# A gated cross-attention and spiking feed-forward kernel: the second layer norm folded into centred weights and a factor on y, the residual add as one VectorE operation, and a new order of the steps

## The chip, the cores and the metric

One core of a Trainium2 chip runs the whole kernel. The metric is the device time of one execution in microseconds (us), as the median of several runs. All data is float32; the products that need accuracy are made from a high and a low half of each factor (three matmuls instead of one, in the fast fp32r form).

## The reference

```python
# x, ctx: (64, 128, 256); attention over the 128 channels, 8 heads of 16; feed-forward over the 256 columns
def layernorm(x): return (x - mean(x, -1)) / sqrt(var(x, -1) + 1e-5)
q = rope(heads(Wq @ layernorm(x) + bq)); k = rope(heads(Wk @ ctx + bk)); v = heads(Wv @ ctx + bv)
attn = Wo @ (softmax(q @ k.T / 4) @ v) + bo
x = x + tanh(g_xattn) * attn
y = (relu(layernorm(x) @ W_fc.T) ** 2) @ W_proj.T          # 256 -> 1024 -> 256
mem = 0; for 5 steps: mem = 0.9 * mem + y - (mem > 1); spikes += (mem > 1)
out = x + tanh(g_ffn) * spikes / 5
```

The number of spikes depends on y alone, so the kernel counts the thresholds that y exceeds (five comparisons).

## The kernel before

**Units.** The 64 batches are worked on in 32 units of two (`NB = 2`). Every tile is 128 partitions by 512 columns, two batches side by side. Each engine has its own instruction stream, a loop over iterations i with a body of 64 slots. `SCHEDULE` (lines 87 to 101) gives every step a slot; `due` (line 104) turns it into the unit: a step written with `ahead` a and slot s runs, in iteration i, for unit i + a - s // 64 at place s % 64 of that engine. So the table is an order written out by hand for PE, VectorE (DVE), ScalarE (ACT), GpSimd (POOL) and the DMA queue of SyncE (SP). Engines wait for one another with semaphores only; within an engine nothing is overtaken, so a step that waits holds up all that stand behind it.

**The steps of a unit.** `stats1`, `norm1` (DVE, line 581) and `rs1` (POOL, line 367) make the first layer norm; `xn_high`, `xn_low`, `ctx_high`, `ctx_low` split its result and ctx in halves. `q`, `k`, `v` (PE, lines 704 and 728) project them; `q_out`, `k_out`, `v_out` (ACT) copy them out of PSUM. `turned` (DVE), `scaled`, `rope` (POOL) turn q and k; `high_qk` (ACT) and `low_qk` (POOL, line 246) split them into the tile `parts`. Six transfers then spread `parts` over the tile `stack` (`stack_parts`, line 270 on, SP), three for each batch: the stack of a unit holds for each of the 8 heads q and k in 48 rows, batch 0 in partitions 0 to 47, batch 1 in 64 to 111.

**Scores.** For each head h `max` (PE, line 771) makes q times k, and `take_max` (DVE, line 630) its maxima; there is one pair of banks for it, so max h+1 waits for take_max h. `turn_max` (PE) and `max_parts` (DVE, lines 614 and 616) turn the maxima and split them, and four small transfers (`stack_max`, SP, line 334) put them under q in the stack. `score` (PE, line 785) makes the shifted scores of a head, `exp` (ACT, line 511) their exponentials; score h+1 waits for exp h, again for want of a second pair of banks. `v_product` (PE, line 802) makes the weighted sums of two heads and `u_out` copies them. `move_sums`, `move_v` (SP), `recip` (DVE), `put_sums`, `spread_sums` (SP) and `gated` (POOL) divide by the sums.

**After the attention.** `wo` (PE, line 737) makes the output product in the bank `ga`; `attn` (ACT, line 503) scales it by the gate, adds the bias and copies it; `x2` (POOL, line 404) adds the residual; `stats2` (DVE), `rs2` (POOL, lines 365 and 367) and `norm2` (DVE, line 581) make the second layer norm; `turn` (PE, line 748) transposes it, `xh` and `xl` split it. `fc` 0 to 3 (PE, line 826) are the first feed-forward product, in the banks `gb` and `ga` in turn; `relu`, `square`, `high` (ACT) and `low` (POOL, line 373) follow each. `proj` 0 to 7 (PE, line 840) are halves of the second product; `y_out` (ACT) copies y; `count` 0 to 5 (DVE, lines 591, 596, 601) count and write `fo`; `store` (SP, line 325) sends it. `ga` is shared by q, v, wo, turn and two of the fc, so each of them waits until the one before has been read.

**Which units meet.** In PE's stream the scores of unit u stand between the max steps of unit u+1. The order of one iteration before, with the unit beside a step as an offset:

```
score0 [0] proj5 6 [-3] score1 max1 [+1] proj7 turn [-2] score2 v_product0 max2 score3 fc0 score4 max3
v_product1 score5 max4 fc1 score6 max5 fc2 score7 max6 fc3 max7 proj0 1 turn_max wo v_product2 3
proj2 3 q k proj4 v max0 [of the unit after] score0
```

**What the stack waits for.** `stack_parts` of unit u+2 needs `low_qk` of that unit and score7 of unit u, as the two share one of two stacks. On SP `stack_max` of unit u+1 stands right behind, so its packets go behind those of the stack, and score0 of unit u+1 waits for them.

Of the kernel before, what the change touches and what calls it, by code (L numbers as in the profile page):

```python
# [16 lines left out]
NB = 2  # L17
# [63 lines left out]
def wait(eng, sem, value):  # L81
# [6 lines left out]
    "q": [45], "k": [50], "v": [51], "max": [55, 62, 72, 83, 89, 91, 100, 101], "turn_max": [103],  # L88
    "score": [58, 61, 67, 80, 82, 85, 90, 98], "v_product": [69, 83, 108, 108], "wo": [105],
    "turn": [64], "fc": [80, 89, 96, 100], "proj": [102, 103, 108, 108, 114, 123, 124, 126],  # L90
    "q_out": [22], "k_out": [22], "v_out": [29], "ctx_high": [60], "xn_high": [59],
    "exp": [29, 29, 39, 42, 45, 50, 53, 79], "u_out": [53, 87], "attn": [80], "xh": [35],
    "relu": [50, 53, 61, 74], "square": [50, 61, 73, 83], "high": [52, 71, 80, 84], "y_out": [40],
    "ctx_low": [52], "rs1": [34], "scaled": [21], "rope": [33], "gated": [52], "x2": [62],
    "rs2": [19], "low": [46, 58, 58, 68], "stats1": [40], "norm1": [48], "xn_low": [61],
    "turned": [2, 12], "take_max": [8, 14, 36, 41, 42, 46, 50, 52], "max_parts": [55],
    "recip": [24], "stats2": [0], "norm2": [11], "xl": [24], "count": [43, 49, 54, 56, 59, 61],
    "load_x": [12], "load_ctx": [23], "load_residual": [20], "stack": [43, 45], "stack_max": [47],
    "move_sums": [3], "move_v": [28], "put_sums": [36], "spread_sums": [39], "store": [56],
    "high_qk": [45], "low_qk": [34],  # L100
# [10 lines left out]
def build(nc, x, ctx_in, gx, gf, wq, wk, wv, wo, bq, bk, bv, bo, wfc, wproj, cos, sin, eye, out,  # L111
# [7 lines left out]
    with ctx:  # L119
# [9 lines left out]
        def sem(name):  # L129
# [5 lines left out]
        wv_sb, wo_sb = sb("wv_sb", [C, C]), sb("wo_sb", [C, C])  # L135
        eye_sb = sb("eye_sb", [128, 128])
# [19 lines left out]
        st2, mv2, ve2, rs2 = (sb("st2", [128, NB, 6]), sb("mv2", [128, NB, 2]),  # L156
                              sb("ve2", [128, NB]), sb("rs2", [128, NB]))
# [15 lines left out]
        attn = sb("attn", [128, W])  # L173
        xn2 = sb("xn2", [128, NB, T])
# [23 lines left out]
        st2_done, mv2_done, ve2_done, rs2_done, xn2_done = (  # L198
            sem(n) for n in ("st2_done", "mv2_done", "ve2_done", "rs2_done", "xn2_done"))
# [12 lines left out]
        on_done, wo_mm, attn_out, x2_done = (  # L212
            sem(n) for n in ("on_done", "wo_mm", "attn_out", "x2_done"))
# [39 lines left out]
        def _(sp):  # L253
            def once(i):

                if i == -LEAD:
# [12 lines left out]
                    sp.wait_ge(s_const, 6)  # L269
# [12 lines left out]
            def body(at):  # L282
                for s in range(SLOTS):
# [42 lines left out]
                    for b in range(NB):  # L326
                        if u := due(at, s, 2, "stack", b):
                            stack_parts(u, b)
# [15 lines left out]
        def _(pool):  # L344
# [4 lines left out]
            def once(i):  # L349

                if i == -LEAD:
                    for p in range(2):
                        nc.gpsimd.memset(vp[p][:, :, :, D:2 * D], 1.0).then_inc(s_const, 1)
                    for p in range(2):
                        pool.wait_ge(s_const, 2 + NB * p)
# [59 lines left out]
        def _(act):  # L415
            def once(i):
# [8 lines left out]
                if i == 0:  # L425
                    act.wait_ge(s_bias, 1)
# [486 lines left out]
```

## Time and profile before

| | |
|---|---|
| median of 3 runs | 1071.64 us (1068.33 to 1072.5) |
| the profiled execution | 1068.8 us, span 1067.0 us, mean granted TensorE clock 0.915 |
| PE matmuls busy | 921.7 us, 86% |
| DVE busy | 738.7 us, 69% |
| ACT busy | 676.6 us, 63% |
| POOL busy | 626.2 us, 59% |
| DMA | 106.72 MB, mean 100 GB/s |

The span runs from the first to the last instruction of the profiled execution, so its own time is 1.8 us more. A busy PE is not PE at its peak: the ends of matmuls are modelled and overlap the next one, so the cost of a step on PE is read from start to start. Waits are read in two ways: as the idle time in front of an instruction, with what ended it, and as the gap between two starts less the work in it.

### The profile page before, as it was taken

To read this page: it belongs to the slowest core of one execution; us is meant where nothing else is said; L and a number is where in the kernel's file an instruction comes from. 1 tells how busy PE (TensorE), PEld (TensorE's weight loads), DVE (VectorE), ACT (ScalarE), POOL (GpSimd) and SP (SyncE) were. 2 spreads that over 40 slices of the span, in tenths; PEclk is the share of its full clock that TensorE was granted. 3 is DMA by queue.
4 is the path that set the end of the run, shared out by engine and by line. 5 is a ranking of instruction groups with operands and counts; after the bars stand their busy time and mean duration, and the time that the engine had idled before them with its cause. 6 is when DMAs were issued, how large, how long until landed. Compare 5 with 4: busy or idle time off the path is not lost.

```text
span 1067.0 us, 21329 instructions
## 1 busy us (share of the span) xinstructions
PE 921.7 (86%) x7874; PEld 716.7 (67%) x7874; DVE 738.7 (69%) x1132; ACT 676.6 (63%) x995; POOL 626.2 (59%) x457
## 2 busy tenths in 40 slices
PE   1376799999999999989999999999989999898996
PEld 1243477777667777766777777767777777666776
DVE  5566557876777777677777777677777777765633
ACT  2143467776666676666767767576667677665763
POOL 4333366665667665566676657576666566663343
PEclk9656689999999999899999999899999999988999
DMA  5626665655666665466666655466666556566120
GB/s 159 96 52 109 107 102 86 106 102 102 108 121 113 96 104 99 94 105 121 112 117 98 105 102 110 90 120 117 117 103 99 100 101 112 105 102 93 43 52 20
DMA packets 123478, 106.72 MB, mean 100 GB/s; under 512 B 22000, under 2 KB 123120, under 8 KB 123376
## 3 DMA queue, kind: packets, MB, share of 16 engines
q1 hardware_dynamic: 123376, 105.37, 55.7%
q8 instruction: 63, 1.03, 0.5%
q14 instruction: 39, 0.32, 0.1%
HBM read 36.11 MB, written 8.91 MB: 42 GB/s over the span
## 4 chain that ended last, share of the span: by engine, by line
PE 56%; DMA 23%; DVE 7%; SPq 7%; issue 4%; ACT 2%; POOL 1%; POOLq 0%; DVEq 0%; ACTq 0%
DMA stack<-mparts 18%; PE score_banks L785 11%; PE y_bank L840 11%; PE gb L826 9%; PE ga L826 9%; PE max_banks L771 7%; PE u_bank L802 6%; SPq L334 5%; DMA stack<-parts 4%; DVE cnt L596 2%; PE ga L748 1%; DVE mx L630 1%; ACT probs L511 1%; SPq L278 1%; DVE mparts L616 1%
## 5 line engine op out<-in xcount | busy, mean ns | idle before, releaser
L630 DVE TENSOR_REDUCE mx<-max_banks 128x4 f32<-128x1024 f32 x256 | 313.7, 1225 | 195.1 <-PE max_banks L771 194.8
L511 ACT ACTIVATE probs<-score_banks 128x1024 f32<-128x1024 f32 x256 | 261.6, 1022 | 157.4 <-PE score_banks L785 152.9
L373 POOL TENSOR_TENSOR hid_lo<-hidden,hid_hi 128x512 fp32r<-128x512 f32 x128 | 187.3, 1472 | 62.5 <-ACT hid_hi L444 52.6
L771 PE MATMUL max_banks<-stack 48*128 48x256 f32 x1024 | 125.7, 326 | 69.8 <-DMA stack<-parts 57.3
L840 PE MATMUL y_bank<-wproj_hi,hid_hi 128*128 128x256 f32 x512 | 169.4, 331 | 0.7 <-POOL hid_lo L373 0.7
L840 PE MATMUL y_bank<-wproj_hi,hid_lo 128*128 128x256 f32 x512 | 154.6, 302 | 0.0
L840 PE MATMUL y_bank<-wproj_lo,hid_hi 128*128 128x256 f32 x512 | 154.2, 301 | 0.0
L785 PE MATMUL score_banks<-stack 50*128 50x256 f32 x1024 | 138.4, 352 | 16.5 <-ACT probs L511 9.6
L771 PEld LDWEIGHTS max_banks<-stack 48*128 48x128 f32 x1024 | 85.6, 204 | 99.8 <-DMA stack<-parts 63.2
L246 POOL TENSOR_TENSOR parts<-qk,parts 128x1024 fp32r<-128x1024 f32 x31 | 73.7, 2377 | 121.5 <-ACT parts L475 121.5
L802 PE MATMUL u_bank<-probs,vp 128*32 128x256 f32 x2048 | 137.6, 400 | 0.0
L840 PEld LDWEIGHTS y_bank<-wproj_hi,hid_hi 128*128 128x128 f32 x512 | 107.3, 210 | 29.7 <-issue 17.4
L785 PEld LDWEIGHTS score_banks<-stack 50*128 50x128 f32 x1024 | 85.3, 206 | 62.3 <-ACT probs L511 25.3
L596 DVE SCALAR_TENSOR_TENSOR cnt<-y_sb,cnt 128x512 f32<-128x512 f32 x128 | 126.0, 984 | 1.5
L241 POOL TENSOR_TENSOR qk<-scaled,turned 64x1024 f32<-64x1024 f32 x31 | 73.3, 2365 | 76.4 <-DVE turned L643 76.4
L840 PEld LDWEIGHTS y_bank<-wproj_hi,hid_lo 128*128 128x128 f32 x512 | 108.9, 213 | 1.1
L840 PEld LDWEIGHTS y_bank<-wproj_lo,hid_hi 128*128 128x128 f32 x512 | 108.6, 212 | 0.0
L802 PEld LDWEIGHTS u_bank<-probs,vp 128*32 128x32 f32 x2048 | 58.4, 113 | 64.3 <-ACT probs L511 21.2
L643 DVE TENSOR_TENSOR turned<-qk,sin_sb 32x1024 f32<-32x1024 f32 x64 | 79.8, 1247 | 22.0 <-issue 10.6
L386 POOL TENSOR_TENSOR ca_lo<-ca,ca_hi 128x512 fp32r<-128x512 f32 x32 | 41.0, 1281 | 86.6 <-ACT ca_hi L452 86.6
L462 ACT ACTIVATE qk<-ga,bq_sb 128x512 f32<-128x512 f32 x32 | 22.1, 690 | 106.6 <-PE ga L704 98.6
L232 POOL TENSOR_TENSOR scaled<-qk,cos_sb 64x1024 f32<-64x1024 f32 x31 | 77.0, 2482 | 20.5 <-ACT qk L462 17.3
(87 smaller groups left out, 1903.3 us busy)
## 6 DMA issues: line engine op xcount, KB each, us to landing
stack<-parts SPq DMA_DIRECT2D x192, 256.0 KB, 7.5
xa<-in_x SPq DMA_DIRECT2D x32, 256.0 KB, 3.0
ca<-in_ctx SPq DMA_DIRECT2D x32, 256.0 KB, 4.0
xr<-in_x SPq DMA_DIRECT2D x32, 256.0 KB, 3.6
oc<-usb SPq DMA_DIRECT2D x128, 64.0 KB, 2.6
rec<-scratch SPq DMA_DIRECT2D x128, 64.0 KB, 2.2
out<-fo SPq DMA_DIRECT2D x32, 256.0 KB, 6.4
stack<-mparts SPq DMA_DIRECT2D x128, 8.0 KB
```

What stands on the lines that cost most here:

```text
L232: arith.tensor_tensor(scaled[:, :, :].rearrange("p n (b t) -> p (n b) t", b=NB), qk[u.par][0:H * ROT, :, :].rearrange("p n (b t) -> p (n b ...
L246: arith.tensor_tensor(parts[:, 1:4:2, :], qk[u.par][:, :, :], parts[:, 0:4:2, :].bitcast(F32), ALU.subtract).then_inc(lo_qk_done, 1)
L373: nc.gpsimd.tensor_tensor(hid_lo[:, f, :, :], hid[f % 2], hid_hi[:, f, :, :].bitcast(F32), ALU.subtract).then_inc(lo_done, 1)
L511: nc.scalar.activation(probs[:, 2 * (h % 4):2 * (h % 4) + 2, :, :], score_banks[:, :, :].rearrange("p b (n t) -> p b n t", n=2), ACT.Exp, ...
L596: nc.vector.scalar_tensor_tensor(out=cnt[n % 2][:, :], in0=y, scalar=thresholds[n], in1=cnt[(n - 1) % 2][:, :], op0=ALU.is_gt, op1=ALU.add ...
L630: nc.vector.tensor_reduce(mx[u.par][:, :, :, h], max_banks[:, :, :].rearrange("p b (n t) -> p n b t", n=2), AX.X, ALU.max, negate=True).th ...
L643: nc.vector.tensor_tensor(turned[dst:dst + half, :, :].rearrange("p n (b t) -> p (n b) t", b=NB), qk[u.par][src:src + half, :, :].rearrang ...
L771: last = nc.tensor.matmul(max_banks[:, b, half * T:(half + 1) * T], q[rows, half * 128:half * 128 + 128], k[rows, :], start=True, stop=True)
L785: last = nc.tensor.matmul(score_banks[:, b, half * T:(half + 1) * T], k[rows, half * 128:half * 128 + 128], q[rows, :], start=True, stop=True)
L802: last = nc.tensor.matmul(u_bank[32 * j:32 * j + 32, (g % 2) * T:(g % 2 + 1) * T], vp[u.par][:, 2 * b + half, h, :], probs[:, 2 * (h % 4) ...
L826: last = nc.tensor.matmul(dst[:, half * 256:half * 256 + 256], w[:, dc, f0:f0 + 128], xx[p][:, dc, :], start=(n == 0), stop=(n == 5))
L840: last = nc.tensor.matmul(y_bank[:, b * T:(b + 1) * T], hh[:, f, half, b * C:(b + 1) * C], w[:, 2 * f + half, :], start=(f == 0 and half = ...
```

## The change

Five edits. (1) The weight Wfc has, for each output, its mean over the 256 inputs taken off, once, at the start (a product with a matrix of 1/256 on PE, two subtractions on DVE); x2 goes unnormalised through `turn`, `fc`, `relu` and `square`, and as y is of second degree in x2, `y_out` multiplies it by 1 / (var + eps), one factor for each row and batch, so it becomes two ACT operations. `norm2`, `rs2` and the tiles xn2 and rs2 go; `inverse2` (two DVE operations of 128 by 2) comes. (2) The gate of the attention goes into a copy of Wo, made once; `attn` (ACT) and `x2` (POOL) become one DVE operation that reads `ga` from PSUM. (3) `q`, `v` and `turn` now wait for x2 where they waited for attn or xn2. (4) The six transfers of the stack go with the batches in turn, in one step instead of two. (5) All slots are new. The new order of PE's iteration:

```
score0 [-1] max0 [0] fc2 [-3] score1 max1 fc3 score2 max2 v_product0 score3 max3 proj0 score4 max4
v_product1 score5 proj1 max5 score6 score7 max6 v_product2 3 max7 proj2 wo [-2] turn_max proj3
q [+2] k v [+1] proj4 turn [-2] proj5 6 7 fc0 1 [-2]
```

and of DVE's, from the last maxima of a unit on:

```
take_max7 xn_low x2 max_parts stats2 turned0 xl turned1 recip count0 take_max0 count1 count2
take_max1 count3 take_max2 3 count4 take_max4 count5 stats1 take_max5 6 inverse2 norm1
```

POOL's is scaled, rope, low0, low_qk, low1, rs1, gated, ctx_low, low2, low3; SP's is move_sums, move_v, put_sums, load_residual, load_x, spread_sums, load_ctx, store, stack, stack_max. Between exp0 and exp7 ACT has relu1, square1, exp1, high_qk, exp2, exp3, high1, exp4, exp5, u_out0, exp6, relu2.

```diff
@@ stack_parts (SP)
-            def stack_parts(u, b):
+            def stack_parts(u):
                 wait(sp, lo_qk_done, u.count(1, 1))
                 wait(sp, score_mm, u.count(PAIRS, -PAIRS))
-                cols = slice(b * T, (b + 1) * T)
                 for n, (qp, kp) in enumerate(zip(Q_PARTS, K_PARTS)):
-                    first = HALF * b + n
-                    sp.dma_start(stack[u.par][first:HALF * b + KROWS:3, :, :, :].bitcast(F32),
-                                 parts[:, qp:kp + 3:2 + kp - qp, cols].bitcast(F32)
-                                 ).then_inc(stacked[u.par], 16)
+                    for b in range(NB):
+                        first = HALF * b + n
+                        sp.dma_start(stack[u.par][first:HALF * b + KROWS:3, :, :, :].bitcast(F32),
+                                     parts[:, qp:kp + 3:2 + kp - qp, b * T:(b + 1) * T].bitcast(F32)
+                                     ).then_inc(stacked[u.par], 16)
@@ body of POOL
-                    if u := due(at, s, -1, "x2"):
...
-                        nc.gpsimd.tensor_tensor(
-                            x2[u.par][:, :, :], xr[u.par][:, :, :],
-                            attn[:, :].rearrange("p (b t) -> p b t", b=NB), ALU.add
-                        ).then_inc(x2_done, 1)
-                    if u := due(at, s, -2, "rs2"):
-                        inverse_deviation(u, mv2, ve2, rs2, mv2_done, ve2_done, rs2_done, xn2_done)
@@ body of ACT
-                        nc.scalar.activation(y_sb[:, :], y_bank[:, :], ACT.Copy).then_inc(y_out, 1)
+                        wait(act, iv2_done, u.count(1, 1))
+                        for b in range(NB):
+                            last = nc.scalar.activation(y_sb[:, b * T:(b + 1) * T], y_bank[:, b * T:(b + 1) * T],
+                                                        ACT.Copy, scale=iv2[u.par][:, b:b + 1])
+                        last.then_inc(y_out, 1)
...
-                    if u := due(at, s, -1, "attn"):
...
-                        nc.scalar.activation(attn[:, :], ga[:, :], ACT.Identity,
-                                             scale=gate_x[:, :], bias=bias_o[:, :]).then_inc(attn_out, 1)
@@ once and body of DVE
+                    nc.vector.tensor_scalar(wo_gated[:, :], wo_sb[:, :], gate_x[:, :], None, ALU.mult
+                                            ).then_inc(s_wo, 1)
...
                 if i == -1:
+                    dve.wait_ge(s_mean, 1)
+                    for n in range(2):
+                        nc.vector.tensor_tensor(wfc_sb[:, n, :], wfc_sb[:, n, :],
+                                                score_banks[:, :, :].rearrange("p n f -> p (n f)"),
+                                                ALU.subtract).then_inc(s_centred, 1)
+                    dve.wait_ge(s_centred, 2)
                     split(wfc_sb, wfc_hi, wfc_lo, 0)
...
+                    if u := due(at, s, -1, "x2"):
+                        wait(dve, wo_mm, u.count(1, 1))
+                        wait(dve, xr_in[u.par], u.pair_count(16, 16))
+                        wait(dve, fo_done, u.count(1, -1))
+                        wait(dve, xt_mm, u.count(1, -1))
+                        nc.vector.scalar_tensor_tensor(
+                            out=x2[u.par][:, :, :], in0=ga[:, :].rearrange("p (b t) -> p b t", b=NB),
+                            scalar=bias_o[:, :], in1=xr[u.par][:, :, :], op0=ALU.add, op1=ALU.add
+                        ).then_inc(x2_done, 1)
...
-                    if u := due(at, s, -2, "norm2"):
-                        wait(dve, xt_mm, u.count(1, 0))
-                        normalize(u, xn2, x2[u.par], mv2, rs2, rs2_done, xn2_done)
+                    if u := due(at, s, -2, "inverse2"):
...
+                        nc.vector.tensor_scalar(ve2[:, :], mv2[:, :, 1], EPS, None, ALU.add).then_inc(ve2_done, 1)
+                        wait(dve, ve2_done, u.count(1, 1))
+                        nc.vector.reciprocal(iv2[u.par][:, :], ve2[:, :]).then_inc(iv2_done, 1)
@@ once of PE, i == -1
+                    pe.wait_ge(s_ffn, 32)
+                    for f in range(2):
+                        for n in range(2):
+                            last = nc.tensor.matmul(score_banks[:, f, :], mean_sb[:, :],
+                                                    wfc_sb[:, n, f * 512:(f + 1) * 512],
+                                                    start=(n == 0), stop=(n == 1))
+                    last.then_inc(s_mean, 1)
+                    pe.wait_ge(s_wo, 1)
@@ steps of PE
-                wait(pe, attn_out, u.ahead(-4).count(1, 1))
+                wait(pe, x2_done, u.ahead(-4).count(1, 1))
...
-                wait(pe, attn_out, u.ahead(-3).count(1, 1))
+                wait(pe, x2_done, u.ahead(-3).count(1, 1))
...
-                nc.tensor.matmul(ga[:, :], wo_sb[:, :], on[:, :], start=True, stop=True).then_inc(wo_mm, 1)
+                nc.tensor.matmul(ga[:, :], wo_gated[:, :], on[:, :], start=True, stop=True).then_inc(wo_mm, 1)
...
-                wait(pe, xn2_done, u.count(1, 1))
+                wait(pe, x2_done, u.count(1, 1))
...
-                        last = nc.tensor.transpose(ga[:, o:o + 128], xn2[:, b, dc * 128:(dc + 1) * 128],
+                        last = nc.tensor.transpose(ga[:, o:o + 128], x2[u.par][:, b, dc * 128:(dc + 1) * 128],
```

## Rows read from the trace of the kernel before

**Rows 1.** The page: the granted clock in 40 slices of the span, in tenths.

```profile
PEclk9656689999999999899999999899999999988999
```

**Rows 2.** The timeline of PE in one period: start, duration, what, idle before.

```profile
525.88 0.50 PE L785 MATMUL score_banks<-stack 50*128 50x256 f32 x4 [0.22 <-DMA stack<-mparts]
...
539.96 0.51 PE L785 MATMUL score_banks<-stack 50*128 50x256 f32 x4
540.30 0.40 PE L771 MATMUL max_banks<-stack 48*128 48x256 f32 x4
...
545.33 1.93 PE L802 MATMUL u_bank<-probs,vp 128*32 128x256 f32 x32
...
549.53 0.50 PE L704 MATMUL ga<-xn_hi,wqk_hi 128*128 128x512 f32 x1 [0.71 <-DVE xn_lo L678]
...
551.73 1.05 PE L728 MATMUL ga<-wv_sb,ca 128*128 128x128 f32 x8
...
554.42 0.50 PE L771 MATMUL max_banks<-stack 48*128 48x256 f32 x4 [1.65 <-DMA stack<-parts]
555.16 0.50 PE L785 MATMUL score_banks<-stack 50*128 50x256 f32 x4 [0.23 <-DMA stack<-mparts]
```

**Rows 3.** The timeline of SP's queue behind that score7.

```profile
540.55 4.18 SPq L278 DMA_DIRECT2D stack<-parts  x6
545.51 2.83 SPq L334 DMA_DIRECT2D stack<-mparts  x4
```

**Rows 4.** The chain of waits in order of time: start, duration, what.

```profile
526.38 1.62 PE y_bank L840 x12
...
540.70 1.57 PE ga L826 x12
...
547.71 7.41 DMA stack<-mparts
```

**Rows 5.** Busy time by stretch, a stack in flight; last columns: clock, DMA share, GB/s.

```profile
513.00:519.00 6.00, 6.00 (x61) 4.03 (x60) 5.28 (x7) 5.28 (x9) 5.46 (x4) 1.00 1.11 157
```

**Rows 6.** The timeline of DVE and ACT behind max0 and score0.

```profile
555.04 1.23 DVE L630 TENSOR_REDUCE mx<-max_banks 128x4 f32<-128x1024 f32 x1 [1.83 <-PE max_banks L771]
555.70 1.03 ACT L511 ACTIVATE probs<-score_banks 128x1024 f32<-128x1024 f32 x1 [2.29 <-PE score_banks L785]
```

**Rows 7.** Groups by line and form: count, busy us, mean ns, idle before.

```profile
L246 POOL TENSOR_TENSOR parts<-qk,parts 128x1024 fp32r<-128x1024 f32 x31 | 73.7, 2377 | 121.5 <-ACT parts L475 121.5
...
L367 POOL TENSOR_TENSOR rs<-ve,minus_half 128x2 f32<-128x2 f32 x64 | 70.0, 1093 | 5.0
...
L404 POOL TENSOR_TENSOR x<-xr,attn 128x512 f32<-128x512 f32 x32 | 48.7, 1522 | 46.7 <-DVE fo L601 43.6 <-ACT attn L503 3.1
...
L737 PE MATMUL ga<-on,wo_sb 128*128 128x512 f32 x64 | 33.7, 609 | 0.3 <-POOL on L398 0.3
...
L503 ACT ACTIVATE attn<-ga,bias_o,gate_x 128x512 f32<-128x512 f32 x32 | 24.9, 778 | 7.6 <-PE ga L737 7.5
...
L581 DVE TENSOR_SCALAR xn<-x,mv,rs 128x256 f32<-128x256 f32 x64 | 23.7, 412 | 4.6 <-POOL rs L367 3.6
...
L663 DVE TENSOR_TENSOR xl<-ga,xh 128x512 fp32r<-128x512 f32 x32 | 22.1, 689 | 19.7 <-ACT xh L490 19.4
```

**Rows 8.** One line: all counts of 109 to 1003 us, shortest, median, longest.

```profile
L596 DVE SCALAR_TENSOR_TENSOR cnt<-y_sb,cnt x112: 682/865/1664, 173.1 to 1002.5; 128x512 f32<-128x512 f32 x112
```

**Rows 9.** The timeline: two counts of DVE beside two adds of POOL.

```profile
544.12 3.43 POOL L373 TENSOR_TENSOR hid_lo<-hidden,hid_hi 128x512 fp32r<-128x512 f32 x2
...
545.42 2.67 DVE L596 SCALAR_TENSOR_TENSOR cnt<-y_sb,cnt 128x512 f32<-128x512 f32 x2
```

**Rows 10.** The timeline of PE: first score0, last score7, last wo.

```profile
62.00 0.63 PE L785 MATMUL score_banks<-stack 50*128 50x256 f32 x4
...
1018.96 0.51 PE L785 MATMUL score_banks<-stack 50*128 50x256 f32 x4
...
1039.02 1.12 PE L737 MATMUL ga<-on,wo_sb 128*128 128x512 f32 x2 [0.26 <-POOL on L398]
```

More of the change, by code:

```diff
@@ L87 @@
 SCHEDULE = {
[L88 to L100, printed above, removed]
+    "q": [46], "k": [47], "v": [47], "max": [69, 72, 76, 79, 87, 91, 100, 107], "turn_max": [107],
+    "score": [65, 70, 74, 78, 84, 90, 91, 96], "v_product": [76, 88, 101, 103], "wo": [107],
+    "turn": [51], "fc": [59, 63, 69, 72], "proj": [83, 90, 107, 109, 111, 117, 117, 117],
+    "q_out": [13], "k_out": [15], "v_out": [17], "ctx_high": [72], "xn_high": [71],
+    "exp": [24, 29, 37, 37, 38, 43, 54, 58], "u_out": [45, 68], "xh": [17],
+    "relu": [20, 28, 57, 63], "square": [21, 28, 67, 74], "high": [23, 38, 67, 75], "y_out": [18],
+    "ctx_low": [54], "rs1": [31], "scaled": [14], "rope": [28], "gated": [43], "x2": [71],
+    "low": [29, 30, 63, 63], "stats1": [52], "norm1": [61], "xn_low": [70], "turned": [16, 17],
+    "take_max": [26, 30, 34, 36, 43, 56, 58, 65], "max_parts": [73], "recip": [18], "stats2": [9],
+    "inverse2": [59], "xl": [16], "count": [19, 26, 29, 33, 37, 46], "load_x": [27],
+    "load_ctx": [46], "load_residual": [23], "stack": [56], "stack_max": [61], "move_sums": [6],
+    "move_v": [12], "put_sums": [22], "spread_sums": [43], "store": [53], "high_qk": [37],
+    "low_qk": [30],
 }
@@ L155, in build @@
                               sb("ve1", [128, NB]), sb("rs1", [128, NB]))
-        st2, mv2, ve2, rs2 = (sb("st2", [128, NB, 6]), sb("mv2", [128, NB, 2]),
-                              sb("ve2", [128, NB]), sb("rs2", [128, NB]))
+        st2, mv2, ve2 = sb("st2", [128, NB, 6]), sb("mv2", [128, NB, 2]), sb("ve2", [128, NB])
+        iv2 = two("iv2", [128, NB])
         qk = two("qk", [128, 2, W])
@@ L197, in build @@
             sem(n) for n in ("st1_done", "mv1_done", "ve1_done", "rs1_done", "xn_done"))
-        st2_done, mv2_done, ve2_done, rs2_done, xn2_done = (
-            sem(n) for n in ("st2_done", "mv2_done", "ve2_done", "rs2_done", "xn2_done"))
+        st2_done, mv2_done, ve2_done, iv2_done = (
+            sem(n) for n in ("st2_done", "mv2_done", "ve2_done", "iv2_done"))
+        s_mean, s_centred, s_wo = sem("s_mean"), sem("s_centred"), sem("s_wo")
         q_mm, k_mm, v_mm = sem("q_mm"), sem("k_mm"), sem("v_mm")
@@ L325, in body @@
                         sp.dma_start(out_u[u.k], fo[u.par][:, :, :]).then_inc(stored[u.par], 16)
-                    for b in range(NB):
-                        if u := due(at, s, 2, "stack", b):
-                            stack_parts(u, b)
+                    if u := due(at, s, 2, "stack"):
+                        stack_parts(u)
                     if u := due(at, s, 1, "stack_max"):
@@ L499, in body @@
                             high_half(u, f)
-                    if u := due(at, s, -1, "attn"):
-                        wait(act, wo_mm, u.count(1, 1))
-                        wait(act, x2_done, u.count(1, 0))
-                        nc.scalar.activation(attn[:, :], ga[:, :], ACT.Identity,
-                                             scale=gate_x[:, :], bias=bias_o[:, :]).then_inc(attn_out, 1)
                     for h in range(PAIRS):
@@ L736, in project_out @@
                 wait(pe, v_out, u.ahead(2).count(1, 1))
-                nc.tensor.matmul(ga[:, :], wo_sb[:, :], on[:, :], start=True, stop=True).then_inc(wo_mm, 1)
+                nc.tensor.matmul(ga[:, :], wo_gated[:, :], on[:, :], start=True, stop=True).then_inc(wo_mm, 1)
             def turn(u):
-                wait(pe, xn2_done, u.count(1, 1))
+                wait(pe, x2_done, u.count(1, 1))
                 wait(pe, v_out, u.ahead(3).count(1, 1))
-                wait(pe, attn_out, u.count(1, 1))
                 wait(pe, relu_done, u.ahead(-1).count(FCH, FCH))
```

29 lines of the change are left out of this document (15 added, 14 removed).

## The prediction

> **What bounds the kernel now.** I read the page first for its shares and its clock, then the chain of waits in order of time, then the timelines of PE, SP, DVE and ACT over one period at full clock. The page alone would mislead: PE is busy 86% of the span, yet it is not what ends last in half of each period. The period is 29.28 us, from score0 at 525.88 to score0 at 555.16 [rows 2]. I cut it at score7. The **score stretch**, score0 to score7, takes 14.08 us and PE works through nearly all of it. The **gap stretch**, score7 (539.96) to the next score0, takes 15.20 us and holds 0.71 + 1.65 + 0.23 = 2.59 us in which PE stands idle [rows 2]. The idle time ends with transfers: the six of the stack start 0.59 us after score7, are issued in 4.18 us, and the four of the maxima behind them land 7.41 us after the last was issued, exactly when score0 starts [rows 3, 4]. While they run all 16 DMA engines are busy (share 1.11) [rows 5]. So the loop is score stretch (PE) plus stack transfer (DMA): 14.08 + 15.20.
>
> Over the run, score0 of unit 0 stands at 62.00 and score7 of unit 31 at 1018.96 [rows 10]: 31 periods of (956.96 - 14.08) / 31 = 30.4 us. The 1.1 us above 29.28 I put down to the slices in which the granted clock is 0.8 or less of full, which stand mostly at the start and are scattered behind it [rows 1]. That is an inference, since no row separates the two.
>
> **The fold.** Per unit it removes attn, 0.78 us of ACT, the add of POOL, 1.52, the second rs, 1.09, and 2 x 0.41 of normalising on DVE [rows 7]. It adds x2 on DVE. No such operation is in the trace. Bounds: 0.69 (xl reads the same bank with one tensor beside it) and 0.98 (no saving over a slowed count); I take 0.85, between xl [rows 7] and the median count of 0.865, which is the same form of instruction [rows 8]. inverse2 is two operations on 2 columns; I allow 0.1 to 0.4 us with the waits, 0.25. DVE thus gets 0.82 lighter and 1.1 heavier: it is not relieved. ACT and POOL were not on the path, so their savings cost and give nothing in the steady state. y_out in two halves costs ACT some 0.2 more, hidden before relu0, which waits for fc0. What the fold buys is latency from wo to turn: 0.78 + 1.52 + 1.09 + 0.82 plus statistics, against 0.85. That is what lets the order put turn, fc0 and fc1 ahead of score0.
>
> **The order, gap stretch.** PE's work in it was 15.20 - 2.59 = 12.6. Out go fc3 (1.57), proj0 and 1 (1.62) and max0 (0.4): 3.6. In come proj5 to 7 (three halves of 1.62, 2.4), turn (half of the eight matmuls of v, 0.5) and fc0, fc1 (3.1): 6.0 [rows 2, 4]. Work: 15.0. New waits: q needs x2. Counted from score7: score and max 0.34 each, two v_products 1.93, so max7 starts at 2.6; its maxima come 0.62 later and take 1.23 [rows 2, 6], to 4.45; xn_low 0.69, x2 0.85, to 6.0; PE arrives at 5.7 (proj2, wo, turn_max, proj3): 0.3. v needs q_out and has only k in front of it now, where k and proj4 filled the 2.20 from q to v [rows 2]: 0.3. Together 15.6, less 0.1 as six halves of proj in a row lose fewer changes: **15.5**. The DMA side of the same stretch stays at 15.20 at most, so PE, not the transfer, ends this stretch, and the 2.59 of idling are filled.
>
> **The batches in turn.** The first half of the transfer moves 157 GB/s with the last loads in it [rows 5]. If two transfers to different halves of the partitions ran side by side, the 12 us that the engines are busy could fall to 6; if not, nothing is gained. I take 0.6 us, and it is worth nothing to the sum, since 15.20 is below 15.5 already. It only adds margin. The Trainium skill (SBUF — State Buffer, section Door 1: The DMA port swizzle) says that two concurrent DMAs, at partition 0 and at 64, were only 6% faster than one, as they serialize; by that the transfer would be shortened by some 0.7 us, an estimate. No run here shows it yet.
>
> **SP's queue.** store and load_ctx now stand ahead of the stack, where the DMA engines were idle; move_sums and move_v come right behind stack_max and so behind the stack's packets. recip needs those sums, and stands before count0 and take_max0 on DVE. The maxima land 15.2 after score7, the sums I put at the same 15.2, recip and count0 take 0.8 more: 16.0. take_max0 is wanted at 15.5 + 0.34 + 0.62 = 16.4. So it is hidden by 0.4 us; without that cover each us late is a us of period.
>
> **The order, score stretch.** Work: 14.08 - 0.3 (small gaps) - 6.0 + 3.6 = 11.4. New waits: score7 has nothing but exp6 between it and score6, so 0.54 from score to exp, 1.03 of exp and 0.1 back, 1.67 where the step takes 0.43 [rows 2, 6]: 1.2. From max3 to max4 there is max 0.34, proj0 0.8 and score 0.34, 1.5 us, against 0.5 + 1.23 + 0.05 for the maxima: 0.3. DVE fills the rest: take_max0 to 4 and four counts of 0.865 [rows 6, 8] need 5 x 1.23 + 3.5 = 9.6 of the 9.5 us there: 0.3. Together **13.2**, bounds 12.8 (counts at their shortest, 0.68) and 13.7.
>
> **The sum.** 15.5 + 13.2 = 28.7 against 29.28: -0.58, times 31 is -18 us. Where the clock falls, a PE that waited for DMA lost nothing in a tenth of its time; that cover is gone: a tenth of 1.1 us, times 31, +3. The start: four products with the mean matrix, each two records of 0.61 at full clock and twice that at half [rows 7], partly beside the first stack transfer, two wide subtractions, and the split of Wfc (3.5) now ahead of the first maxima instead of behind: +8 (3 to 10). The end: from score7 of unit 31 to its wo 20.1 us [rows 10] and on through turn; wo and turn come a few steps sooner and the shorter path between them saves 4: -7 (-10 to -3). In all -14: the profiled span goes from 1067 to 1053. The profiled execution is 2.8 us below the median of the runs; against the median, 1071.64 - 14 = **1058**.
>
> **Rivals.**
> (A) Quicker: no wait for q, counts at 0.68, so 28.3; 1045, or 1041 with the end at its best. For it: POOL is freed of 2.6 us a unit, so counts are slowed less often. Against: the chain through exp6 stays.
> (B) Even: DVE becomes the bound of the score stretch, with counts like the slower ones. 13.7 + 15.5 = 29.2, times 31 is -2.5, with +4 for start, end and clock: 1073. For it: DVE gains no room, and take_max now lies in an unbroken row with four counts.
> (C) Slower: count3 meets low_qk. Counted from score0, take_max0 ends at 2.0, counts 1 and 2 at 3.6, take_max1 at 4.8 in the slow case and 4.4 in the quick one; exp1 ends at 3.7, high_qk at 4.7, and low_qk, 2.38 us of POOL [rows 7], starts at 4.75. The two race. Beside adds of 1.3 us two counts took 2.67 together where two alone take 1.4, and the adds 3.43 instead of 2.6 [rows 9]; the longest count took 1.66, 0.98 over the shortest, three quarters of its neighbour [rows 8]. Beside low_qk that is +1.8, less 0.3 of slack: +1.5 a period. If it falls so in every unit, 1058 + 46 = 1104; in every second, 1081. It decides once DVE is 0.4 us late. The Trainium skill (SBUF — State Buffer, section Who interferes with whom) has the shared port as an exclusive lock: a DVE instruction with two inputs in SBUF and a GpSimd one that reads SBUF wait for each other's end. By that rule a count that comes second waits out low_qk's whole 2.38, and one that comes first costs nothing on DVE; rows 9 agree with it in that both sides were stretched.
> (D) Slower: the sums land 1 us after my 15.2, as they queue behind the full stack, and recip pushes take_max0: +0.6 a period, 1077 and up.
> (E) The saving is not where the change says: the fold alone, in the old order, would give nothing in the steady state, as the transfer binds there.
>
> **How the numbers follow.** My forecast 0.45 (1048 to 1068), A 0.15, B 0.15, C 0.20, D 0.05; E is about the parts, not the whole. About 0.5% is what a measurement of this kernel can tell from no change, 1066.3 to 1077.0. Faster: 0.38 of the forecast, all of A, 0.01 of B: 0.54. Same: 0.07 of the forecast and 0.11 of B: 0.18. Slower: the rest of B, C and D: 0.28. The range 1036 to 1096 takes in A with both ends at their best and C up to four units in five; the forecast's own is 1048 to 1068.
>
> **What would show it.** Right: idle time before score0 and max0 for DMA near 0, a gap stretch of 15.5, a score stretch of 13.2, a wait of score7 for exp6 of 1.2, and idle time of q for x2. Wrong: PE still idling for the stack; counts of 2 us or more beside L246; DVE idle for the sums before take_max0; the first score0 much later than 70 us; PE's starts showing a gap stretch above 16.

## The result, and the profile after

The kernel after takes **1038.6 us** in the median (four runs, 1028.9 to 1045.3) against 1072.1 for the kernel before on the same chip: a ratio of 0.968 (0.964 to 0.972). The slowest of the four, 1045.3, counts as a slow run; without it the median is 1035.2. I had said 1058, in a range of 1036 to 1096. The direction was right, the size was not: 33 us are gone where I had 14. The profiled execution took 1035.2 us, its span is 1033.4 us, and its mean granted clock 0.935 (0.915 before).

From the page of the kernel after: the engines' busy time, the granted clock in slices, and the first line of the chain that ended last. Below them is the same line of the chain before.

```profile
PE 910.6 (88%) x7882; PEld 688.9 (67%) x7882; DVE 755.9 (73%) x1167; ACT 684.6 (66%) x995; POOL 550.7 (53%) x362
...
PEclk8656689999999799999999999999999999999999
...
PE 74%; DVE 11%; ACT 5%; DMA 3%; issue 3%; SPq 3%; POOL 1%; DVEq 0%; ACTq 0%; POOLq 0%
```

```profile
PE 56%; DMA 23%; DVE 7%; SPq 7%; issue 4%; ACT 2%; POOL 1%; POOLq 0%; DVEq 0%; ACTq 0%
```

DMA has left the chain almost entirely (3%, where it had 23%), and behind the start only one slice is below 0.9, where four are in [rows 1]. The same stretches as in [rows 2], PE's timeline in a quick period, from score7 to the next score0:

```profile
710.86 0.50 PE L803 MATMUL score_banks<-stack 50*128 50x256 f32 x4 [1.12 <-ACT probs L498]
711.20 0.40 PE L787 MATMUL max_banks<-stack 48*128 48x256 f32 x4
...
716.64 0.47 PE L721 MATMUL ga<-xn_hi,wqk_hi 128*128 128x512 f32 x1
...
718.36 1.16 PE L745 MATMUL ga<-wv_sb,ca 128*128 128x128 f32 x8
...
725.75 0.50 PE L803 MATMUL score_banks<-stack 50*128 50x256 f32 x4
```

The gap stretch takes 725.75 - 710.86 = 14.89 us and shows no idle time, where 2.59 us stood before. (q starts 5.78 us after score7, 0.10 behind the end of x2, so x2 still decides when q starts.) The score stretch is 13.1 us in such a period (14.08 before). So the quick period is 28.0, and 17 of the 31 are that quick or quicker; the mean over the run is (990.45 - 64.90 - 12.2) / 31 = 29.5, from the starts of the first score0 and the last score7, less the last score stretch. The other 14 periods have score stretches of 15.5 to 18.1 or gap stretches of 16.4 and more. Two things explain them, and both can be read in the trace.

**Two counts that meet POOL.** The timeline of DVE, POOL and PE in a slow period, score0 at 578.86:

```profile
579.53 0.35 DVE L620 RECIPROCAL rsums<-sums 128x32 f32<-128x32 f32 x1 [2.51 <-DMA sums<-usb]
579.55 1.29 POOL L373 TENSOR_TENSOR hid_lo<-hidden,hid_hi 128x512 fp32r<-128x512 f32 x1
579.80 1.33 DVE L587 TENSOR_SCALAR cnt<-y_sb 128x512 f32<-128x512 f32 x1
...
583.73 2.38 POOL L246 TENSOR_TENSOR parts<-qk,parts 128x1024 fp32r<-128x1024 f32 x1 [2.89 <-ACT parts L463]
584.63 2.03 DVE L592 SCALAR_TENSOR_TENSOR cnt<-y_sb,cnt 128x512 f32<-128x512 f32 x1
586.58 1.21 DVE L626 TENSOR_REDUCE mx<-max_banks 128x4 f32<-128x1024 f32 x1
587.85 0.50 PE L787 MATMUL max_banks<-stack 48*128 48x256 f32 x4 [1.14 <-DVE mx L626]
```

And the same steps in a quick one, score0 at 725.75:

```profile
726.18 0.35 DVE L620 RECIPROCAL rsums<-sums 128x32 f32<-128x32 f32 x1 [2.28 <-DMA sums<-usb]
726.44 1.51 POOL L373 TENSOR_TENSOR hid_lo<-hidden,hid_hi 128x512 fp32r<-128x512 f32 x1
726.45 0.36 DVE L587 TENSOR_SCALAR cnt<-y_sb 128x512 f32<-128x512 f32 x1
```

recip waits for the sums, whose transfer stands behind that of the stack on SP. In the slow period it starts 0.67 us after score0, in the quick one 0.43. With the later start the first count begins behind low0 of POOL and takes 1.33 us instead of 0.36; then DVE is 1.2 us late at count3, which begins behind low_qk and takes 2.03 instead of 0.68, to 0.55 us behind low_qk's end (586.11); PE stands 1.14 us before max3. That alone makes a score stretch of 15.5, as in five score stretches behind 150 us in which the clock stayed. In this period the granted clock then halves as well, and the score stretch takes 16.9. The stretches of 3.4 us on both sides (columns: stretch, its length, busy time of PE, PEld, DVE, ACT, POOL, granted clock, DMA share, GB/s):

```profile
585.90:589.30 3.40, 2.26 (x24) 1.48 (x18) 2.80 (x3) 1.57 (x3) 1.14 (x2) 1.00 0.10 34
589.30:592.70 3.40, 3.40 (x28) 1.81 (x28) 3.10 (x6) 1.02 (x1) 0.36 (x1) 0.51 0.02 5
592.70:596.00 3.30, 2.18 (x22) 1.71 (x22) 1.83 (x6) 2.87 (x4) 2.12 (x3) 0.99 0.23 79
```

**The wait for exp6.** In some periods the 1.12 us in front of score7 (above) are followed by another such stretch of half clock, and then the gap stretch takes 16.4 instead of 14.9.

The granted clock also says what the kernel before lost. Its idle time before max0 and score0 [rows 2] comes in every period. In one of them, PE's timeline and the stretches around it:

```profile
827.27 0.50 PE L771 MATMUL max_banks<-stack 48*128 48x256 f32 x4 [1.65 <-DMA stack<-parts]
827.83 0.73 PE L785 MATMUL score_banks<-stack 50*128 50x256 f32 x4
```

```profile
824.50:827.90 3.40, 1.69 (x16) 1.29 (x15) 1.26 (x3) 1.33 (x3) 3.32 (x4) 1.00 0.79 127
827.90:831.30 3.40, 3.40 (x16) 3.00 (x16) 3.16 (x4) 1.02 (x1) 1.06 (x2) 0.51 0.62 192
831.30:834.70 3.40, 3.40 (x39) 2.43 (x38) 2.09 (x3) 2.26 (x3) 2.36 (x1) 0.99 0.46 127
...
555.00:558.40 3.40, 3.24 (x28) 2.84 (x29) 3.27 (x5) 1.67 (x2) 1.09 (x1) 1.00 0.58 179
```

PE waits for the stack, and right behind the wait the clock is at 0.51, the lower of its two levels (1.2 of 2.4 GHz), for 3.4 us, in which 16 matmuls are done instead of 28 to 39. The period that I had read for the prediction is the last row: there the clock stayed. Counted over the trace, the kernel before has 22 such falls behind 150 us, all but two between 0.4 us before and 1.6 us after the start of a score stretch, which then takes 15.5 instead of 14.1. (In every kernel's count the last fall lies behind the last period.)

### The profile page after: what moved, and what is told of

Its sections match the earlier page's. It is cut to its first block, busy times and chain, and to the rows that moved or that the text cites. A ratio compares the mean times of both kernels' runs of the same rounds, so it can differ in the third digit from the quotient of the medians.

```text
span 1033.4 us, 21197 instructions
## 1 busy us (share of the span) xinstructions
PE 910.6 (88%) x7882; PEld 688.9 (67%) x7882; DVE 755.9 (73%) x1167; ACT 684.6 (66%) x995; POOL 550.7 (53%) x362
## 4 chain that ended last, share of the span: by engine, by line
PE 74%; DVE 11%; ACT 5%; DMA 3%; issue 3%; SPq 3%; POOL 1%; DVEq 0%; ACTq 0%; POOLq 0%
PE y_bank L858 17%; PE u_bank L820 13%; PE score_banks L803 10%; PE max_banks L787 8%; PE ga L844 7%; PE gb L844 7%; DVE mx L626 4%; ACT probs L498 4%; PE ga L745 3%; DVE cnt L592 3%; PE ga L721 3%; PE ga L754 3%; PE gb L721 2%; PE ga L764 2%; DMA sums<-usb 1%
## 5 line engine op out<-in xcount | busy, mean ns | idle before, releaser
L373 POOL TENSOR_TENSOR hid_lo<-hidden,hid_hi 128x512 fp32r<-128x512 f32 x128 | 175.7, 1381 | 96.7 <-ACT hid_hi L432 96.5
L820 PE MATMUL u_bank<-probs,vp 128*32 128x256 f32 x2048 | 151.7, 429 | 0.1
L858 PE MATMUL y_bank<-wproj_hi,hid_lo 128*128 128x256 f32 x512 | 143.8, 281 | 0.0
L858 PE MATMUL y_bank<-wproj_lo,hid_hi 128*128 128x256 f32 x512 | 143.5, 280 | 0.0
L639 DVE TENSOR_TENSOR turned<-qk,sin_sb 32x1024 f32<-32x1024 f32 x64 | 100.3, 1567 | 35.9 <-ACT qk L450 25.3
L232 POOL TENSOR_TENSOR scaled<-qk,cos_sb 64x1024 f32<-64x1024 f32 x31 | 104.7, 3379 | 12.9 <-issue 9.8
L592 DVE SCALAR_TENSOR_TENSOR cnt<-y_sb,cnt 128x512 f32<-128x512 f32 x128 | 100.6, 786 | 1.5
L858 PEld LDWEIGHTS y_bank<-wproj_hi,hid_lo 128*128 128x128 f32 x512 | 97.6, 191 | 0.5 <-issue 0.5
L858 PEld LDWEIGHTS y_bank<-wproj_lo,hid_hi 128*128 128x128 f32 x512 | 97.1, 190 | 0.0
L432 ACT ACTIVATE hid_hi<-hidden 128x512 fp32r<-128x512 f32 x128 | 80.5, 629 | 3.1
```

Source lines behind the costliest of these rows:

```text
L232: arith.tensor_tensor(scaled[:, :, :].rearrange("p n (b t) -> p (n b) t", b=NB), qk[u.par][0:H * ROT, :, :].rearrange("p n (b t) -> p (n b ...
L373: nc.gpsimd.tensor_tensor(hid_lo[:, f, :, :], hid[f % 2], hid_hi[:, f, :, :].bitcast(F32), ALU.subtract).then_inc(lo_done, 1)
L432: nc.scalar.activation(hid_hi[:, f, :, :], hid[f % 2], ACT.Copy).then_inc(hi_done, 1)
L592: nc.vector.scalar_tensor_tensor(out=cnt[n % 2][:, :], in0=y, scalar=thresholds[n], in1=cnt[(n - 1) % 2][:, :], op0=ALU.is_gt, op1=ALU.add ...
L639: nc.vector.tensor_tensor(turned[dst:dst + half, :, :].rearrange("p n (b t) -> p (n b) t", b=NB), qk[u.par][src:src + half, :, :].rearrang ...
L820: last = nc.tensor.matmul(u_bank[32 * j:32 * j + 32, (g % 2) * T:(g % 2 + 1) * T], vp[u.par][:, 2 * b + half, h, :], probs[:, 2 * (h % 4) ...
```

## The experiments

Two theories. **T1**, the prediction's: the fold and the new order fill the idle time, and the batches in turn add nothing. **T2**, formed on the trace after: the kernel before loses to its wait for the stack twice, as idle time and as a lower clock behind it, so that anything that shortens or fills the wait wins more than the wait itself; and the new order gives part of it back through the two places above. All kernels were compared with the kernel before on the chip they ran on. Its medians there ran from 1069.7 to 1071.3. The four to six runs of one changed kernel spread by 2 to 16 us, so differences of a few us between two of them say little. What is counted in a trace is of one execution, which need not be the median one: those of e9 (993.4 us) and e11 (1001.5) are among the quickest of their kernels, that of e6 (1015.7) is the slowest.

### e1 and e2: the batches in turn, alone and undone

e1 is the kernel before with edit 4 alone; e2 the kernel after without it.

```diff
-                for n, (qp, kp) in enumerate(zip(Q_PARTS, K_PARTS)):
-                    for b in range(NB):
+                for b in range(NB):
+                    for n, (qp, kp) in enumerate(zip(Q_PARTS, K_PARTS)):
```

> The kernel before with one edit: the six stack transfers with the batches in turn; sums, slots and steps as they were. Order theory (the gain is the filled gap stretch; the batches in turn save the 0.6 us that I took): the gap stretch, score7 to score0, goes from 15.2 to 14.6 us, 31 x 0.6 = 18 us less, some 1053. Transfer theory (in the changed kernel, in a late unit with little work on PE, score0 came 13.55 us after score7 and it ended with the transfer, 1.7 less than the 15.2 of before; that is the batches in turn): the gap stretch goes to 13.5 or to what PE needs there, 12.6 of work and 0.7 of waiting, so 1.7 less, 31 x 1.7 = 53 us less, some 1020, and then this edit alone is worth more than the whole change.

> The changed kernel with the three transfers of batch 0 ahead of the three of batch 1 again. Order theory: PE needs 14.9 us in the gap stretch, the transfer as it was 15.2, so at most 0.3 more a unit: 0 to 10 us more than the changed kernel. Transfer theory: the gap stretch stays 14.9 to 15.2 as well, since PE binds there, but idle time before score0 and max0 with the transfer as releaser appears. A rise by 30 us or more would mean that the transfer has no cover in the new order.

Measured: e1 **1010.4** us, ratio 0.945 (0.940 to 0.950); e2 **1088.4**, 1.019 (1.013 to 1.025). The part that I had put at nothing gains 5.5% alone, more than the whole change, and without it the change loses 1.9%. PE's timeline of e1 at the end of a gap stretch, and the stretch behind it:

```profile
518.58 0.51 PE L770 MATMUL max_banks<-stack 48*128 48x256 f32 x4 [0.74 <-DMA stack<-parts]
519.32 0.50 PE L784 MATMUL score_banks<-stack 50*128 50x256 f32 x4 [0.24 <-DMA stack<-mparts]
```

```profile
519.30:522.70 3.40, 3.38 (x29) 2.98 (x30) 3.34 (x4) 1.82 (x2) 1.90 (x1) 1.00 0.35 95
```

The wait is 0.9 us shorter than the 1.65 of [rows 2], the gap stretch 14.2 instead of 15.0 to 15.2, and the clock seldom falls behind it: 4 falls after 150 us against 22. A gain of 0.8 in 31 periods is 25 us; the other 34 are mostly the clock, the score stretch being 14.35 in the mean instead of 15.38.

In e2 the stack takes longer again, and the sums behind it with it. From the list of waits, of e2 and of the kernel after (us in all, times, longest):

```profile
DVE rsums L620 <- DMA sums<-usb: 80.0, 30, 5.9
```

```profile
DVE rsums L620 <- DMA sums<-usb: 62.7, 30, 4.6
```

The later recip loses the race in most periods of e2: counts of over 1.5 us are 21 of 128 (10 after), the longest takes 2.9 us, and there are 19 falls of the clock behind 150 us.

### e5 and e12: nothing but filling

e5 leaves the transfer of the kernel before as it is and puts useless work into PE's wait: six matmuls into a bank that max0 overwrites. e12 puts three of them into e1.

```diff
+                    if u.k >= 4:
+                        for _ in range(6):
+                            nc.tensor.matmul(max_banks[:, 0, :], wqk_hi[:, 0, :], wfc_hi[:, 0, 0:512],
+                                             start=True, stop=True)
```

> The kernel before with six more matmuls of 128x512 (about 0.23 us each at full clock) into the free maxima banks, between v and the wait of max0 for the stack, from unit 4 on. They compute nothing that is used; no transfer, wait or order is changed. Clock theory (the 1.65 and 0.23 us of idling for the stack bring the granted clock to half for a stretch of 3.4 us at the start of the score stretch, in two units of three, and that, not the transfer's length, is most of what e1 gained): the gap stretch stays 15.0 to 15.2, the score stretch falls from a mean of 15.4 to 14.2, nearly no stretch at half clock is left, 30 to 40 us less, 1030 to 1040. Transfer theory (the 59 us of e1 are the shorter transfer): no change, or a little more.

> e1 with three filler matmuls of 128x512 in front of max0's wait, from unit 4 on. Question: what the order and the fold are worth once neither kernel loses the clock. The transfer ends the gap stretch at 14.2 to 14.3, the score stretch is 14.1: a period of 28.3 to 28.4 against 28.0 of e9. So 31 x 0.2 = 5 us below e1, 1003 to 1008, and e9 (998) is then some 7 us ahead by its steady period and its shorter end, less a start that is later by 3. If the filler delays max0 or the clock falls elsewhere, 1010 or more.

Measured: e5 **1032.9**, 0.965 (0.963 to 0.966); e12 **1008.1**, 0.941 (0.936 to 0.946). PE's timeline of e5 before max0:

```profile
560.91 1.63 PE L768 MATMUL max_banks<-wfc_hi,wqk_hi 128*128 128x512 f32 x6
562.79 0.50 PE L775 MATMUL max_banks<-stack 48*128 48x256 f32 x4 [0.24 <-DMA stack<-parts]
```

The gap stretch of e5 is as long as before (15.06 in the mean, 14.99 before), as the stack still ends it. Yet 38 us are gone: the score stretch is 14.21 in the mean (1.17 x 32 = 37 us less), and falls of the clock behind 150 us are 2. So those 38 us were the clock alone, and what brought it down was the wait. The mean granted clock of the whole run is a poor guide to this: it is 0.976 in the profiled execution and 0.954 to 0.959 in the other three, whose times agree within 2.4 us. What counts is where the falls stand. That settles T2's first half. In e1 there was little left of it: the filler of e12 is worth 2 us, less than the spread of its runs.

### e6 and e11: recip out of the way

```diff
-    ... "recip": [18], ...
+    ... "recip": [27], ...
```

e6 is the kernel after with recip behind take_max0 and count1, e11 with it behind count0 alone (slot 20).

> The changed kernel with recip at slot 27 instead of 18: on DVE it stands behind take_max0 and count1 and no longer in front of count0. Race theory (where the sums land late, count0 comes behind low0 of POOL and waits it out, 1.33 us instead of 0.36; all that follows is 1 us late, count3 then starts behind low_qk and takes 2.0 instead of 0.68; the idle time of PE that follows brings the clock down): the score stretches of 15.5 become 13.1, the period 28.0 to 28.3 for all units, counts at 0.68, some 1000 to 1010. If the slow units come from the clock alone, no change (1030 to 1040).

> The changed kernel with recip behind count0 but still in front of take_max0 (slot 20). Race theory in its narrow form (what starts the late units is count0 meeting low0): count0 now runs before the sums land and before low0, take_max0 starts as soon as max0 is there or recip is over, at most 0.3 late: nearly all score stretches 13.1, close to e6, 1005 to 1015. In its wide form (any lateness of the sums in front of take_max0 makes count3 lose against low_qk): between, 1015 to 1035.

Measured: e6 **1007.6**, 0.942 (0.937 to 0.947); e11 **1008.4**, 0.943 (0.938 to 0.948). DVE's wait for the sums goes from 62.7 us to this, and the counts of e6 to 2 of over 1.5 us; the score stretch is 13.1 in every steady period of both:

```profile
DVE rsums L620 <- DMA sums<-usb: 1.8, 1, 1.8
```

So the race cost the kernel after 31 us by the medians, 28 by the ratios. e11 shows that the wait for the sums has only to be out of count0's way: one place in the order decides. Of the 12 falls that remain in e6, 11 begin 13.1 to 13.7 us after score0, behind the wait of score7 for exp6.

### e8, e9 and e10: something between score6 and score7

e8 moves proj2 of the kernel after between score6 and score7; e9 has this and e6's edit; e10 is e6 with the transfers batch by batch.

```diff
-    ... "proj": [83, 90, 107, 109, 111, 117, 117, 117],
+    ... "proj": [83, 90, 91, 107, 111, 117, 117, 117],
```

> The changed kernel with proj2 between score6 and score7, in PE's 1.1 us of waiting for exp6, and proj3 where proj2 was. Filled wait: the score stretch stays 13.1, the gap stretch loses 0.8 of work, but q then waits for x2 some 0.5 longer: 14.9 to 14.6; with fewer idle times the half-clock stretches at the end of the score stretch become rarer. 10 to 20 us less than the changed kernel. If q's wait eats all of it: no change.

> e6 and e8 together: recip at slot 27, proj2 between score6 and score7. In e6 the races are gone (score stretch 13.1) but 11 gap stretches are 16.4 instead of 14.9, each with a stretch at half clock that starts 13.1 to 13.7 us after score0, where PE waits 1.1 us for exp6; in e8 those are nearly gone and the races stay. If the two causes are separate and add up: score stretch 13.1, gap stretch 14.9, period 28.0 to 28.1, 31 x 0.7 = 20 us below e6, some 985 to 992. If the clock falls elsewhere instead (q now waits 0.5 for x2), as e6, 1000 to 1010.

> e6 with the transfers batch by batch. In e2 the same edit cost 50 us. Race theory (it cost so much because the sums, which queue behind the stack, landed later still, so that nearly every unit lost the race): here recip is out of the way, the gap stretch becomes the transfer's 15.2 instead of 14.9, and only the clock can add to that: 10 to 25 us above e6, 1017 to 1033. If the longer transfer itself costs 50 us, 1055 or more.

Measured: e8 **1036.1**, 0.968 (0.964 to 0.972); e9 **998.1**, 0.933 (0.929 to 0.936); e10 **1017.9**, 0.952 (0.948 to 0.955). e8 is no gain over the kernel after: its gap stretches of 16.4 are gone (14.91 in the mean against 15.23, 10 us), but the race stays and costs that much more in this execution (13 counts of over 1.5 us against 10, score stretches of 14.53 in the mean against 14.17). With the race away the same edit is worth 9.5 us. PE's timeline of e9, one period and the start of the next:

```profile
532.82 0.45 PE L803 MATMUL score_banks<-stack 50*128 50x256 f32 x4
534.39 0.50 PE L803 MATMUL score_banks<-stack 50*128 50x256 f32 x4 [0.22 <-ACT probs L498]
...
540.17 0.47 PE L721 MATMUL ga<-xn_hi,wqk_hi 128*128 128x512 f32 x1 [0.67 <-issue]
...
549.30 0.50 PE L803 MATMUL score_banks<-stack 50*128 50x256 f32 x4
```

score7's wait is 0.22 instead of 1.12, and the work that is gone from the gap stretch comes back as 0.67 before q, since q waits for x2 (its end is at 540.07) as I had said. The period is no shorter than the quick one of the kernel after (549.30 - 534.39 = 14.91, and 13.1), but every steady period is now that quick, and only one fall of the clock is left behind 150 us. The 998.1 are above the 985 to 992 expected all the same: the profiled execution took 993.4 us, and why others come near 1000 no trace here shows. e9 is the fastest kernel of this study, 40 us below the kernel after. e10 shows what edit 4 is worth once the race is away: 10 us, with gap stretches of 14.9 to 15.8, where the stack ends them again, and some of 16.4 where the clock falls. PE needs 14.9 there, and the transfer batch by batch 15.2.

### e3, e4 and e7: the fold in the old order

e3 has both folds (edits 1 to 3) in the old slots, without norm2, rs2, attn, and with x2 on DVE behind xn_low; transfers batch by batch. e4 is e3 with the batches in turn. e7 is e1 with edit 1 only, so attn and x2 stay on ACT and POOL.

```diff
-    ... "attn": [80], ... "rs2": [19], ... "norm2": [11], ...
+    ... "inverse2": [11], ...
```

> The fold (edits 1 to 3) with all slots of before; x2 on DVE at the slot that it had on POOL, inverse2 at that of norm2, transfers batch by batch. If the fold gives nothing where the transfer binds: a gap stretch of 15.2 and the time of before plus the longer start, 1068 to 1078. If attn, the add and rs2 had a price of their own on the path: 1040 or less.

> As e3 with the batches in turn. Order theory: 0.6 us a unit below e3, some 18 us. Transfer theory: 1.7 a unit below e3, some 50 us, if PE has the room: q there waited for xn_low, not for attn, so the fold should move it little against e1 (within 5 us).

> e1 with only the norm half of the fold: centred Wfc, no norm2, no rs2, y scaled by 1/(var + eps) in y_out; attn on ACT and the add on POOL as before, old slots, batches in turn. Theory on e4 (x2 stands on DVE behind the counts and xn_low, so that q waits for it 0.7 us longer, and that idle time brings the clock down in the gap stretch, 16.1 instead of 14.3): here that is gone, and the time is that of e1 plus up to 5 for the start, 1008 to 1018. Rival (the norm part, with its wait in y_out, is what costs): 1040 to 1055 like e4.

Measured: e3 **1056.9**, 0.988 (0.984 to 0.991); e4 **1050.6**, 0.981 (0.977 to 0.984); e7 **1021.4**, 0.954 (0.951 to 0.957). PE's timeline of e4 at q:

```profile
512.31 0.48 PE L721 MATMUL ga<-xn_hi,wqk_hi 128*128 128x512 f32 x1 [2.20 <-DVE xn_lo L687]
```

And DVE's just before it:

```profile
509.29 1.66 DVE L597 SCALAR_TENSOR_TENSOR fo<-cnt,gates,x 128x512 f32<-128x512 f32 x1
510.87 0.68 DVE L687 TENSOR_TENSOR xn_lo<-xn,xn_hi 128x512 fp32r<-128x512 f32 x1
511.47 0.74 DVE L655 SCALAR_TENSOR_TENSOR x<-ga,bias_o,xr 128x512 f32<-128x512 f32 x1
```

q waits 2.20 us here, 0.71 in [rows 2]: it needs the bank `ga`, which x2 reads, and starts 0.10 behind the end of x2, not of xn_low. x2 stands on DVE behind the maxima and xn_low, where ACT read the bank at once; that is 0.67 us of the delay. The other 0.9 is a second cost: xn_low itself ends 10.4 us after score7 in the median, where it ends at 9.5 in e1, as the last count (`fo`) takes 1.65 us instead of 0.75. It stands beside a low half of POOL's, which comes sooner now that POOL has no x2. Behind this wait the clock falls in 19 periods, 25.4 to 26.7 us after score0, and the gap stretch is 16.2 in most. So in the old order the x2 on DVE turns e1's gain into a loss of 40 us against e1. The norm fold without it (e7) costs 11 against e1: 6 of them lie in the start, its first score0 being at 66.4 instead of 60.0, and 4 in the 31 periods, whose stretches are nearly e1's (14.39 and 14.26 in the mean against 14.35 and 14.17). e3 is 13 us quicker than before by its ratio though its gap stretches are longer: its fall of the clock has moved to the wait of q, and the score stretches are 14.3 in the mean.

## Why the prediction was right or wrong

**The forecast's sum was too small, by its size and not its sign.** Its terms against the profiled execution (first score0, the 31 periods, the last score stretch, the end):

| term | said | measured | worth |
|---|---|---|---|
| gap stretch at full clock | 15.5 | 14.9 | -0.6 x 31 = -19 us |
| score stretch at full clock | 13.2 | 13.14 | -2 |
| what the rest adds to the periods | +3 | +8 | +5 |
| start, to the first score0 | +8 | +3 | -5 |
| end, behind the last score7 | -7 | -5 | +2 |
| the last score stretch, 12.2 after 13.2 | 0 | -1 | -1 |
| sum | -14 | -33.6 | |

**The step that failed: the gap stretch**, which I had put at 15.0 of work and 0.6 of waits, less 0.1, and which took 14.9. From q to score0 it is 9.1 where I had 9.5, and that is PE's work: matmul groups that stand in a row cost less than their price between scores. The 24 matmuls of fc0 and fc1 take 2.93 us where I took 3.1, and proj5 to 7 2.18 where I took 2.4. The other 0.2 lie ahead of q, which starts 5.78 after score7 where I took 6.0, partly because x2 takes 0.75 where I took 0.85 (bounds 0.69 to 0.98). In the chain of waits of the kernel after, the same groups as in [rows 4], 12 to 18 matmuls each:

```profile
720.88 2.11 PE y_bank L858 x18
722.99 1.41 PE gb L844 x12
724.40 1.42 PE ga L844 x12
```

1.41 us for twelve, where twelve between scores took 1.57 and 1.62 [rows 4]. I had taken 0.1 off for the missing changes of work, and it was 0.4.

**The step that was wrong in kind: "it is worth nothing to the sum".** The shorter transfer is small (0.8 us), as the estimate of 0.6 had it. But the step leaned on PE's 15.5: PE needs 14.9, so the old transfer's 15.20 would have ended the stretch after all. And edit 4 works through two more things that the step had not: it shortens the wait behind which the clock fell, and it brings the sums earlier. In the old order edit 4 is worth 59 us (e1), in the new one 50 with the race (e2) and 10 without (e10 against e6). The Trainium skill (SBUF — State Buffer, section "Can I just issue two DMAs to hit both halves?") has two DMAs at partitions 0 and 64 only 6% faster than one; the 0.8 of some 12 us of transfer here is of that size. So the size was right, and my reading of what 0.8 us are worth was not.

**The clock had the wrong sign.** I wrote that a PE which waits for DMA loses nothing where the clock falls, so that with the wait filled 3 us are lost. e5 shows the reverse: the wait lowered the clock, and filling it gave 38 us. The kernel after gets most of that back too, but pays elsewhere: the two errors lie in one row of the table, +8.

**Rival C happened** in 8 of the periods behind 150 us, at the place given: count3 behind low_qk, 2.03 us against 0.68. The score stretch is +2.4 where I had +1.5, without any fall of the clock: 1.35 of it is count3 and 0.97 count0, which the rival had not. Its start is what rival D names, the sums behind the stack, and count0 behind low0 is the link between the two. I put them at 0.20 and 0.05 as if separate; they are one. The step that failed here is the cover of 0.4 us for take_max0. In those 8 periods recip starts 15.4 to 15.8 us after score7, where I had the sums at 15.2. Recip and count0, which I had at 0.8, take some 1.5 us where count0 meets low0 (0.55 where it does not); and the gap stretch being 0.6 shorter, take_max0 is wanted that much sooner, at 15.9 instead of 16.4, so that the cover was nearly used up even without low0. The Trainium skill (SBUF — State Buffer, section Who interferes with whom) says of the shared port that whoever issues first has it for the whole instruction and the other is blocked. The trace agrees: the late counts end 0.3 and 0.55 us behind POOL's end, and an early one is untouched (0.36 beside 1.51). Waiting out the 1.48 us that low_qk had left and then taking 0.68 makes 2.16 for count3, against 2.03 measured; three quarters of low_qk on top of 0.68, as I had it, makes 2.5.

**Rival E held in part.** The fold alone in the old order gives 1.2% (e3), from where the clock falls, and no shorter stretches at full clock. Rival A had the right quick period (28.3 said, 28.0 measured), B did not come.

**The cause in short.** At full clock the period is shorter by 29.28 - 28.03 = 1.25 us, 39 us in all; the race takes most of what the clock would give on top. Edit 4 alone wins 59, as the old order needed little more than a shorter wait. The fold and the order, added to edit 4, cost 28 us as made (e1 against the kernel after), and are worth 10 to 12 once recip and proj2 are moved (e9 against e12 and e1).

**Left open.** Whether x2 could stand earlier in DVE's old order was not tried. These traces don't settle why falls of the clock come behind some of the 1.1 us waits for exp6 and not behind others, why one kernel's executions differ by up to 16 us, or why the stack moves only some 157 GB/s [rows 5] with all 16 engines busy.

## What to carry to other kernels

Read a kernel's periods over the whole run before reading one of them: the one that looks cleanest is the one in which the clock stayed. A wait of PE that comes back in every period is priced with the falls of the clock behind it, so test it with filler work before anything is rebuilt: e5 alone tells 38 us that the whole sum had not. And where a DVE step waits for a DMA ahead of counts that share a port with POOL, let it wait behind them: one place in the order was worth some 30 us (e11).

## What was not expected of the hardware

In these traces the granted clock fell to half for 3.4 us behind idle times of PE of 1.65 + 0.23 us in a period of 29 us (22 falls before; with 0.74 + 0.24, in e1, 4), and behind single waits of 1.1 us, if less often. A fall at the start of the score stretch costs 1.4 us (15.5 against 14.1), in the gap stretch 1.5 (16.4 against 14.9). A count that starts 0.2 us later beside POOL takes 1.33 us instead of 0.36, so 0.2 us in a transfer becomes 2.4 us of a period.
